# A conv, gate and expert block: the pipeline's fill ordered anew, w1's split moved, the flip moved one slot

## The edit

All engines get a new order for the fill: group 0's chain goes ahead of the stages of groups 1 to 3. On GpSimd the fill loses `low_half` of groups 0, 2 and 3 and both halves of `low_w1`, which become DVE operations, and `add_bw` of groups 2 and 3, which moves into the first turn. ScalarE writes `w1_hi` in one scaled pass for each half of w1, where it scaled w1 in place and then cast it; VectorE multiplies and subtracts in one operation for `w1_lo`. In the fill `finish_first_mix` reads the four PSUM banks of group 0's `y_of` itself, and ScalarE makes no copy of them. Group 1's `transposes` have PSUM bank 2 to themselves. The first turn has an order of its own on PE and ACT; there `flip_gates(0)` stands in slot 2 after `kg_of(2)`, and `add_constant(2)` in slot 4 after `weigh(0, 1)`. In every turn `flip(a)` moves from the end of slot 3 to slot 4, behind its first products, and ACT's `flip_out(a)` between the two Gelus of slot 4. The loads of `w_vbd` are issued by SyncE behind the first two of x, and ScalarE loads its first function table ahead of its DMA issues.

The diff, cut to its core, in the order POOL, ACT, PE, DVE:

```diff
-                pool.wait_ge(w1_high, part + 1)
-                ins = pool.tensor_tensor(w1_lo[:, cols], w1_2[:, cols], w1_hi[:, cols], ALU.subtract)
-                if part == 1:
-                    ins.then_inc(w_split_lo, 1)
-
             def fill():
                 scales_in(0)
-                low_half(0)
                 scales_in(1)
                 low_half(1)
                 add_bw(0)
                 scales_in(2)
-                low_half(2)
-                low_w1(0)
+                inner_scales(0)
                 scales_in(3)
-                inner_scales(0)
-                low_half(3)
+                pool.wait_ge(S["x1_ready"], 1)
+                add_bw(1)
                 scales(0)
-                low_w1(1)
-                add_bw(1)
-                add_bw(2)
-                add_bw(3)
             def turn(g):
                 a, d = g + 1, g + 4
                         finish_mix(a)
                     if p == 1 and has(a):
                         scales(a)
+                    if p in (3, 4) and g == 0:
+                        add_bw(p - 1)
                     if p == 5 and has(d):
                         scales_in(d)
...
                 if part == 0:
                     act.wait_ge(w1_loaded, 32)
-                act.activation(w1_2[:, cols], w1_2[:, cols], ACT.Copy, scale=WSCALE).then_inc(w1_scaled, 1)
-                act.wait_ge(w1_scaled, part + 1)
-                act.copy(w1_hi[:, cols], w1_2[:, cols]).then_inc(w1_high, 1)
+                act.activation(w1_hi[:, cols], w1_2[:, cols], ACT.Copy, scale=WSCALE).then_inc(w1_high, 1)
             def copy_ut(g):
                 act.wait_ge(S["ut_psum"], g + 1)
                 if g > 2:
                     act.wait_ge(S["y_psum"], IMAGES * (g - 2))
-                act.copy(ut[g % 3][:, :], ut_p).then_inc(S["ut_sbuf"], 1)
+                act.copy(ut[g % 3][:, :], ut_p(g)).then_inc(S["ut_sbuf"], 1)
...
                 ins.then_inc(S["y_squared"], 1)
-                if b == 0 and g > 0:
+                if g == 0:
+                    return
+                if b == 0:
...
                 softplus(0)
-                copy_ut(1)
                 prepare_weights()
-                for part in range(3):
-                    copy_vbd(1, part)
                 copy_rg_const()
                 copy_b1()
+                copy_bw()
                 copy_kvt(0)
                 copy_kg(0)
-                softplus(1)
-                scale_w1(0)
-                scale_w1(1)
-                copy_ut(2)
+                high_w1(0)
+                copy_ut(1)
                 for b in range(IMAGES):
                     squares(0, b)
                 for part in range(3):
+                    copy_vbd(1, part)
+                copy_ut(2)
+                softplus(1)
+                for part in range(3):
                     copy_vbd(2, part)
+                flip_out(0)
+                high_w1(1)
                 copy_kvt(1)
                 copy_kg(1)
-                copy_ut(3)
                 softplus(2)
                 gelu_tables()
-                for b in range(IMAGES):
-                    squares(1, b)
-                flip_out(0)
+                squares(1, 0)
+                squares(1, 1)
+                copy_ut(3)
+                squares(1, 2)
+                squares(1, 3)
                 tanh_of(0)
+
+            def first_turn():
+
+                for p in range(EXPERTS):
+                    if p == 3:
+                        copy_kg(2)
+                        copy_wdt(0)
+                        softplus_tables()
+                        softplus(3)
+                        gelu_tables()
+                    if p == 5:
+                        flip_out(1)
+                    gelu(0, HALVES * p)
+                    if p == 6:
+                        tanh_of(1)
+                    if p == 7:
+                        copy_wdt(1)
...
                         softplus_tables()
                         softplus(c)
                         gelu_tables()
-                    if p == 4 and has(a):
-                        flip_out(a)
                     if p == 6 and has(a):
                         tanh_of(a)
                     if p == 7 and has(a):
                         copy_wdt(a)
-                    for unit in range(HALVES * p, HALVES * (p + 1)):
-                        gelu(g, unit)
-                    if p == 1 and g == 0:
-                        copy_wdt(0)
+                    gelu(g, HALVES * p)
+                    if p == 4 and has(a):
+                        flip_out(a)
+                    gelu(g, HALVES * p + 1)
                     if p == 0 and has(c):
                         copy_vbd(c, 0)
...
                 if g == 0:
-                    pe.wait_ge(S["ut_sbuf"], 4)
-                if g < GROUPS - 1:
+                    pe.wait_ge(S["ut_sbuf"], 3)
+                elif g < GROUPS - 1:
                     pe.wait_ge(S["rg_sum"], g + 2)
                 else:
...
+                if first:
+                    pe.wait_ge(w_split_lo, 1 if p < EXPERTS // 2 else 2)
                 for c in range(HALVES * p, HALVES * (p + 1)):
...
-                transposes(1)
-                for part in range(3):
-                    vbd_of(1, part)
                 prepare_rg_const()
+                prepare_bw()
                 kv_of(0)
                 kg_of(0)
+                transposes(1)
                 rg_of(0)
-                transposes(2)
                 for b in range(IMAGES):
                     y_of(0, b)
                 for part in range(3):
+                    vbd_of(1, part)
+                transposes(2)
+                for part in range(3):
                     vbd_of(2, part)
+                flip(0)
                 kv_of(1)
                 kg_of(1)
                 rg_of(1)
-                transposes(3)
-                for b in range(IMAGES):
-                    y_of(1, b)
-                flip(0)
                 pe.wait_ge(w_split, 1)
                 logits_of(0)
-                pe.wait_ge(w_split_lo, 1)
+                y_of(1, 0)
+                y_of(1, 1)
+                transposes(3)
+                y_of(1, 2)
+                y_of(1, 3)
                 pe.wait_ge(prep_act, PREP_B1_S)
                 pe.wait_ge(S["vbd_sbuf"], 3 * FILL_V)
+
+            def first_turn_mixing(p):
+
+                if p == 0:
+                    vbd_of(3, 0)
+                    vbd_of(3, 1)
+                if p == 1:
+                    vbd_of(3, 2)
+                if p == 2:
+                    kv_of(2)
+                if p == 3:
+                    pe.wait_ge(S["wdt_sbuf"], 1)
+                    rg_of(2)
+                if p >= 4:
+                    y_of(2, p - 4)
+                if p == 7:
+                    flip_gates(1)
+                if p >= BEHIND:
+                    second_product(0, p - BEHIND)
+                if p == 2:
+                    kg_of(2)
+                    pe.wait_ge(S["vbd_sbuf"], 3 * FILL_V + 3)
+                    flip_gates(0)
+                if p == 4:
+                    flip(1)
+                if p == 5:
+                    logits_of(1)
+                if p == 7:
+                    transposes(4)
...
                         vbd_of(c, 0)
                     if p == 1 and has(b):
                         kv_of(b)
                     if p == 2 and has(b):
                         rg_of(b)
+                    if p == 4 and has(a):
+                        flip(a)
                     if p >= 4 and has(b):
                         y_of(b, p - 4)
                     if p >= BEHIND:
                         second_product(g, p - BEHIND)
-                    elif g > 0:
+                    else:
                         second_product(g - 1, p - BEHIND + EXPERTS)
                     if p == 0 and has(c):
...
                 dve.wait_ge(S["rstd_y_ready"], 1)
-                dve.wait_ge(S["o_copied"], IMAGES)
-                dve.tensor_tensor(om[:, :, :], o_s[:, :, :], over(rstd_y, C), ALU.mult).then_inc(S["om_ready"], 1)
+                first_o = psum[:, 512 * 3:512 * (3 + IMAGES)].rearrange("p (b n) -> p b n", b=IMAGES)[
+                    :, :, 0:TPI * RG].rearrange("p b (j n) -> p b j n", j=TPI)[:, :, :, D_INNER:RG]
+                by_tile = "p (b j) c -> p b j c"
+                dve.tensor_tensor(om[:, :, :].rearrange(by_tile, j=TPI), first_o,
+                                  over(rstd_y, C).rearrange(by_tile, j=TPI), ALU.mult).then_inc(S["om_ready"], 1)
                 dve.wait_ge(S["om_ready"], 1)
                 dve.wait_ge(S["xbw_ready"], 1)
                 xg = group_of(x1, 0, TILES * C)
...
                 scale_in(0)
+                low_half(0)
                 split_vbd()
+                prepare_weights()
                 centre_in(1)
-                scale_in(1)
-                prepare_weights()
                 step_inputs(0)
                 split_b(0)
                 finish_weights()
```

(149 more changed lines are left out.)

13 lines of the change are left out of this document (6 added, 7 removed).

## What the kernel has to compute

```python
# _ln_c(x): normalised over the channels
xbcdt = u @ W_in                                  # u = _ln_c(x), per image
dt = softplus(xbcdt[..., -8:] + dt_bias)
KV = einsum('bls,blhp->bhsp', B_ssm, V * (dt * A)[..., None])
y  = einsum('bls,bhsp->blhp', C_ssm, KV) + V * D_param
x  = x + (layernorm(y) * ln_gamma + ln_beta) @ W_out
t  = x;  xf = _ln_t(t)
top_w, top_i = top_k(xf @ Wg + bg, 2);  w_dense = one_hot(top_i) weighted by softmax(top_w)
for e in range(8):
    out += w_dense[:, e:e+1] * (gelu(xf @ W1[e] + b1[e]) @ W2[e] + b2[e])
result = t + out
```

## The kernel as it stood

| | before |
|---|---|
| median of 3 runs | 324.03 us (323.66 to 324.91) |
| profiled execution, its time | 323.49 us |
| its span in the profile | 321.7 us |
| PE, DVE, ACT, POOL busy | 278.9, 234.4, 215.7, 163.9 us |
| first expert product of group 0 begins | 53.43 us |
| PE busy from 30 to 40, 40 to 50, 50 to 60 us | 3.86, 3.64, 7.64 us |
| PE's granted clock in these three | 0.81, 0.67, 0.67 |
| DVE busy in these three | 9.48, 9.72, 7.12 us |
| PE busy from 80 to 290 us | 204.1 us of 210 |

### Its profile

One profiled execution on the slowest core, in us unless ns is written; L12 is line 12 of the kernel. 1 busy time (PEld: TensorE's weight loads), 2 busy tenths in 40 slices (PEclk: granted clock), 3 DMA queues, 4 the chain that ended last, 5 costly groups with the idle time before them and its releaser, 6 DMA issues. The chain is left out here.

```text
span 321.7 us, 6295 instructions
## 1 busy us (share of the span) xinstructions
PE 278.9 (87%) x2116; PEld 118.0 (37%) x2116; DVE 234.4 (73%) x717; ACT 215.7 (67%) x424; POOL 163.9 (51%) x131
## 2 busy tenths in 40 slices
PE   0576345899999999999998999899999999899992
PEld 0465232533343434343443334342434323233330
DVE  4879999489949896998879896868576565921224
ACT  1469253897869677977878777966666676557550
POOL 5455482525782099607980598227811681432070
PEclk9997765999999999999999999999999999999998
DMA  4591000074281016401450135102710262127011
GB/s 119 117 199 45 0 0 3 11 168 88 55 178 39 0 39 145 119 0 40 129 124 13 35 80 154 34 9 60 185 49 0 56 174 75 33 65 193 9 33 35
DMA packets 48048, 23.37 MB, mean 73 GB/s; under 512 B 6912, under 2 KB 47504, under 8 KB 48016
## 3 DMA queue, kind: packets, MB, share of 16 engines
q1 hardware_dynamic: 46816, 22.84, 29.4%
q10 hardware_dynamic: 1200, 0.13, 0.3%
HBM read 20.59 MB, written 2.36 MB: 71 GB/s over the span
## 5 line engine op out<-in xcount | busy, mean ns | idle before, releaser
L587 ACT ACTIVATE h<-bank,b_c 128x1024 f32<-128x1024 f32 x128 | 135.7, 1112 | 42.5 <-PE bank L802 41.8
L816 PE MATMUL bank<-h,w_s 128*64 128x512 f32 x512 | 123.5, 604 | 0.0
L1190 DVE SCALAR_TENSOR_TENSOR wy<-bank,b_c,gb 128x512 f32<-128x512 f32 x64 | 47.6, 747 | 48.4 <-PE bank L816 48.0
L802 PE MATMUL bank<-xt,w_hi 64*128 64x512 f16 x512 | 77.8, 382 | 0.0
L262 POOL TENSOR_TENSOR acc<-acc,wy 128x512 f32<-128x512 f32 x46 | 65.6, 1426 | 15.7 <-DVE wy L1190 12.9
L262 POOL TENSOR_TENSOR acc<-wy 128x512 f32<-128x512 f32 x8 | 10.2, 1270 | 90.1 <-PE bank L852 84.2
L816 PEld LDWEIGHTS bank<-h,w_s 128*64 128x64 f32 x512 | 31.2, 136 | 53.2 <-issue 51.3
L802 PE MATMUL bank<-xt,w_lo 64*128 64x512 f16 x256 | 49.1, 380 | 0.0
L802 PEld LDWEIGHTS bank<-xt,w_hi 64*128 64x128 f16 x512 | 19.9, 95 | 36.5 <-ACT h L587 11.4
L939 DVE BATCH_NORM_STATS2 st<-x 128x6 f32<-128x64 f32 x128 | 17.7, 211 | 18.6 <-POOL x L391 14.8
L673 PE MATMUL bank<-ident,us 128*128 128x128 f16 x64 | 6.6, 265 | 16.7 <-POOL us L359 12.2
(11 more groups left out here) (126 smaller groups left out, 430.7 us busy)
## 6 DMA issues: line engine op xcount, KB each, us to landing
gb<-gates_dram SPq DMA_DIRECT2D x128, 128.0 KB, 4.7
out_dram<-out_s SPq DMA_DIRECT2D x8, 256.0 KB, 2.3
w<-in_L_ffn_W_dram SPq DMA_DIRECT2D x2, 512.0 KB, 6.2
x<-in_x_dram SPq DMA_DIRECT2D x2, 256.0 KB, 3.2
x<-in_x_dram SPq DMA_DIRECT2D x1, 512.0 KB, 4.0
w_s<-in_L_ffn_W_dram SPq DMA_DIRECT2D x1, 512.0 KB, 7.3
gates_dram<-wdt SPq DMA_DIRECT2D x8, 32.0 KB, 1.8
w_vbd<-in_L_conv_W_in_dram ACTq DMA_DIRECT2D x2, 36.0 KB, 3.1
```

The lines of the kernel that those rows point to most:

```text
L587: act.activation(h32[c % BUFS][:, :], z_p[c % 2][:, :], ACT.Gelu, bias=b1_c[:, c:c + 1], scale=1.0 / WSCALE).then_inc(S["h_ready"], 1)
L802: ins = pe.matmul(z_p[c % 2][:, k * HALF:(k + 1) * HALF], w[rows, c * P:(c + 1) * P], xt[g % 2][rows, part * HALF:(part + 1) * HALF], star ...
L816: ins = pe.matmul(y_p[e % 2][k * C:(k + 1) * C, :], w2_s[:, c, :], h32[c % BUFS][:, k * HALF:(k + 1) * HALF], start=(c == HALVES * e), sto ...
L1190: dve.scalar_tensor_tensor(out=wy[e % WBUFS][:, :], in0=y_p[e % 2], scalar=b2_c[:, e:e + 1], in1=gb[e][:, :], op0=ALU.add, op1=ALU.mult).t ...
```

## On the chip

The kernel now needs 2.7% more time.

| | before | after |
|---|---|---|
| median | 324.03 us | 333.34 us (331.86 to 333.80, 4 runs) |
| ratio to before, 95% interval | | 1.0273 [1.0239, 1.0307] |
| profiled span | 321.7 us | 331.1 us |
| first expert product begins | 53.43 us | 52.57 us |
| second turn's first product begins | 85.84 us | 98.59 us |

The change makes the kernel 2.7% slower. The last three rows hold the whole account of the two profiled spans: the start gains 0.9 us, the first turn loses 13.6 us, the later turns give back 3.4 us; -0.9 + 13.6 - 3.4 = +9.4 us = 331.1 - 321.7, with the differences rounded.

The account below looks back on a forecast made before the run. PE is nearly always busy from 80 us, so the first turn's start plus waits inside turns set the time; DVE's in-order list bounds the fill. 324.0 + 1.8 (first turn) - 3.3 (later turns) = 322.5 us, range 317.5 to 326.5.

Parts of the forecast that it names:

- The start of the first turn: End of the fill: last y_of of group 1 ends near 52 us, product began at 53.4; start minus 1.5 us.
- the failed step: First turn: later gates and add_constant(2) use up the start's gain and cost 1.8 us more.
- The gates of group 0: First turn, slot 2: gates wait behind kg_of(2); wdt copy moves from 60.20 to 62.6 us, weigh(0, 0) from 67.43 to 69.4.
- `add_constant(2)` behind the second weighing: First turn: with add_constant(2) behind weigh(0, 1), y_of(2, 0) moves from 71.13 to 72.9 us.
- The later turns: Flip in slot 4 lets first products run while PE waits for rg; gain 0.5 us a turn, 3.3 in all.
- The way to the other side: First turn: DVE's backlog also delays wy, 4 us in place of 1.8; flip's gain shrinks to 1: 327 us; slower 0.19.

## Looking back

### Why the prediction was wrong

The forecast was 322.5 us, 1.5 us faster; the kernel took 333.34 us against 324.03, 2.7% slower. The main cause: in the first turn (the experts of group 0) PE stalls twice for VectorE, 5.69 us for `rg_lo` at `y_of(2, 0)`, group 2's first mixing product, and 3.55 us for `wd`, group 1's gate weights, at `flip_gates(1)`, and TensorE's clock falls to 1.2 GHz behind each, which adds 3.4 us. The first turn takes 46.0 us where it took 32.4. Undoing three placements of the first turn (the gate weights of group 1 in slot 6, `add_constant(2)` in slot 3, group 0's gates in slot 1) brought the changed kernel to 323.91 us, 0.9983 [0.9957, 1.0010] of the kernel before, with everything of the new fill still in place. Its first turn still took 35.4 us; the later turns made up for the other 3.0 us.

**The start of the first turn: right in direction, and smaller.** The forecast had the first expert product near 52 us, 1.5 us earlier than 53.43. It came at 52.57, 0.9 us earlier; in another kernel with the old fill it came at 54.13. Group 0's flip came 11.8 us earlier, where about 12 were forecast, in part because its second normalisation was no longer stretched (0.68 us for the subtraction that took 2.62). Most of that was lost again where the forecast had it: group 1's `y_of` stands ahead of the first product, and PE waited 2.19 us for `rg` and 0.33 us for `rg_lo` on VectorE, whose list reaches them behind `scale_v(1)`, the stages of groups 2 and 3 and w1's low half. PE's last 3.5 us ahead of the product ran at 1.2 GHz. That VectorE's list sets the start is read from these waits; no run moved it.

**The first turn: the failed step.** I had it lose 3.3 us (the start's 1.5 us used up and 1.8 us more), all of it from group 0's gates and `add_constant(2)` coming later. It lost 13.6 us. Two terms were missing, at nothing without a reason: the later gate weights of group 1, and the clock behind a stall. And where I had the first weighing wait for the gates, VectorE's own list reached it just as late.

- The gates of group 0. I held that their later transpose delays the first weighing, `weigh(0, 0)`, to 69.4 us, and through it and `add_constant(2)` `y_of(2, 0)` to 72.9 us. The copy moved by 3.1 us and so did `weigh(0, 0)`, to 70.53 us, but with the gates alone put back early, the copy 5.3 us sooner, `weigh(0, 0)` gained 0.2 us and the kernel 1.6 us (331.70). Two chains ended within 0.3 us of each other, and I followed only one. The other was VectorE's own list: the second normalisation of group 1, begun 1.0 us later than before the change and stretched by 1.9 us by the two `add_bw` that the change puts on GpSimd there.
- `add_constant(2)` behind the second weighing. I had seen this one; put back alone, behind the first weighing, it was worth 2.9 us (330.46). All in all `y_of(2, 0)` came at 75.53 us and not at 72.9.
- The gate weights of group 1 in slot 7. I never priced this move; it stands in the diff alone. In slot 6 they stood ahead of the next group's normalisation; in slot 7 they stand behind it and behind `weigh(0, 4)`, and run under GpSimd's operations, where the two small products take 1.10 and 1.30 us in place of 0.23 and 0.22. PE waits 3.55 us. Put back alone, this one placement was worth 6.4 us (326.89 us), the largest single part; the traces show 5.2 us of it, the wait of 3.55 us and 1.7 us of slow product.
- The clock. I priced waits by their length. The first stall of 5.69 us and the second of 3.55 us were each followed by a second product of 3.68 and 3.63 us in place of 1.94; the granted clock was 0.50 and 0.51 while they ran. The Trainium skill, "TensorE: Matmul & The Clock Gate", section "What's actually happening", has it that the clock gate's default is the slow level and that activity releases it. The trace agrees: the slow products begin right behind the two stalls, and the products before and after them run at 1.94 us.

**The later turns: right in size, in part by luck.** I counted 3.3 us, all of it for the moved flip: 0.5 us a turn and not the whole 4.0 us that PE had waited for `rg` in its flips, because the second of slot 4's products also needs a Gelu. (Six turns at 0.5 us are 3.0 us, not 3.3.) The traces give 3.4 us. But with the flip alone moved in the kernel before, the turns fell by 2.2 us and the kernel by 1.7 us (0.9947 [0.9931, 0.9963]). The other 1.1 us lies in the turn of group 6 and was not in the forecast: a wait of PE for `wd` is gone. With the flip alone, a gate product on VectorE there took 1.30 us beside a GpSimd accumulation; in the changed kernel it ran ahead of the accumulation and took 0.23 us. What shifts the two is open.

**The way to the other side.** I named VectorE's backlog in the first turn at 327 us and gave "slower" 0.19. The direction was there, but at a third of the size (3 us of the 9.3): the stall in slot 7 and the clock were not in it.

### What to carry to other kernels

Where engines work through fixed lists, price every move in the diff by asking who waits for the moved result next; the costliest edit here was a few small operations (1.0 us of VectorE where they run undisturbed) put one slot later, and putting them back returned 6.4 us. When two chains end at nearly the same time, shortening one brings little (here 1.6 us for 5.3), so sum both before choosing one. A TensorE stall is not always paid by its length alone (3.55 us of waiting cost 5.2 here): look whether the work behind it runs at the slow clock.

### What the runs showed of the hardware

TensorE's clock after a stall, at the same place in six kernels: after waits of 5.69, 5.48, 4.36 and 3.78 us the following second product took 3.68, 3.54, 3.03 and 3.68 us; after waits of 2.71 and 0.71 us it took 1.94 us. So ending a stall could return more than its length: without the wait of 3.55 us for the gate weights the product behind it took 1.94 us in place of 3.63.

GpSimd and VectorE delay one another operation by operation. While two `add_bw` ran on GpSimd (66.26 to 69.20 us), VectorE's scale took 1.68 us and its cast 1.38 us (0.69 and 0.43 us otherwise), the cast ending 0.3 us behind the second of them. The other way, GpSimd's power of 128x8 took 2.54 us in place of 1.64 and its product 1.72 in place of 1.04, when VectorE's `scale_v(2)` and `low_w1(1)` ran beside them. The Trainium skill, "SBUF — State Buffer", section "SBUF: two separate sides", describes the port pair that the two share as an exclusive lock held for a whole instruction. The delays fit that: VectorE's two gate products, 0.23 us long undisturbed, ended at 92.71 and 93.94 us, 0.1 us behind the GpSimd operations that ended at 92.63 and 93.85 us. In these two cases the price of a small operation is thus the time that the other engine's operation still had to run.
